# A normed-attention stage whose value products, norm sums and reciprocals are rearranged

## The edit

KᵀV is no longer applied to the queries. For each sequence it is multiplied once, in the set-up, with the output weights (`merge`, kept in `merged` by `keep_merged`), and the output matmul takes `merged` in place of `wos`. To do so `keys` puts out KᵀV transposed. The queries themselves are scaled by the reciprocal lengths. The sum over each head goes to 32 rows (8 of them used) for each quarter of 128 tokens of a unit, so four quarters fill 128 rows by 128 columns. Root, floor and reciprocal work on this tile, and a new step `spread` takes it back to 128 rows by 512 columns by four matmuls with 0/1 matrices (`to_head`). These are set up by a memset and four small DMAs.

```diff
+            sp.wait_ge(blank, 2)
+            for g in range(P // ROWS):
+                sp.dma_start(to_head[g * ROWS:g * ROWS + HEADS, g, :],
+                             a["mask"].rearrange("(h s) f -> h s f", s=HD)[:, 0, :]).then_inc(heads_landed, 16)
...
-                for k in range(DT):
-                    for r in range(DT):
-                        mm = pe.matmul(pm[:, 0, k * D:(k + 1) * D], folded[:, b % DEPTH, r, k * P:(k + 1) * P],
-                                       wkv[:, r, :].rearrange("p (o k f) -> p o k f", o=2, k=DT)[:, :, k, :],
-                                       start=(r == 0), stop=(r == DT - 1))
+                for o in range(2):
+                    for k in range(DT):
+                        for r in range(DT):
+                            mm = pe.matmul(pm[:, 0, (o * DT + k) * P:(o * DT + k + 1) * P],
+                                           wkv[:, r, o * D + k * P:o * D + (k + 1) * P], folded[:, b % DEPTH, r, k * P:(k + 1) * P],
+                                           start=(r == 0), stop=(r == DT - 1))
                 mm.then_inc(key_ready, 1)
...
-                    pe.wait_ge(turned_out_0, NT // 2)
-                pe.matmul(pa[:, :], gm[:, b, k, 0, :], qt[:, n % QTS, :], start=True, stop=True).then_inc(g_ready, 1)
+                    pe.wait_ge(merge_kept, B)
+                pe.matmul(pa[:, :], gm[:, b, 0, k, :], qt[:, n % QTS, :], start=True, stop=True).then_inc(g_ready, 1)
 
             def norms(n):
                 pe.wait_ge(prod_ready, n + 1)
                 if n:
                     pe.wait_ge(norm_ready, n)
                 else:
-                    pe.wait_ge(fold_kept, B)
-                pe.matmul(pn[:, :], mask[:, :], prod[:, n % DEPTH, :], start=True, stop=True).then_inc(n_ready, 1)
-
-            def against_values(n):
-                b, k = n // DT * CH // S, n % DT
+                    pe.wait_ge(merge_kept, B)
+                for g in range(P // ROWS):
+                    mm = pe.matmul(pn[g * ROWS:(g + 1) * ROWS, 0:P], per_head[:, :], prod[:, n % DEPTH, g * P:(g + 1) * P],
+                                   start=True, stop=True)
+                mm.then_inc(n_ready, 1)
+
+            def spread(n):
+                pe.wait_ge(inv_ready, n + 1)
                 if n >= DEPTH:
                     pe.wait_ge(scaled_ready, n - DEPTH + 1)
-                elif n == 0:
+                else:
+                    pe.wait_ge(heads_landed, 16 * (P // ROWS))
                     pe.wait_ge(gm_ready, B)
+                    pe.wait_ge(vb_ready, 1)
+                for g in range(P // ROWS):
+                    mm = pe.matmul(pm[:, n % DEPTH, g * P:(g + 1) * P], to_head[:, g, :], inv[:, n % DEPTH, :],
+                                   start=True, stop=True)
+                mm.then_inc(spread_ready, 1)
+
+            def merge(b):
+                pe.wait_ge(gm_ready, b + 1)
+                if b == 0:
+                    pe.wait_ge(weights_ready, 2)
+                    pe.wait_ge(turned_out_0, NT // 2)
+                elif b == 1:
+                    pe.wait_ge(fold_kept, B)
                 else:
-                    pe.wait_ge(vb_ready, 1)
-                pe.matmul(pm[:, n % DEPTH, :], gm[:, b, k, 1, :], qt[:, n % QTS, :], start=True, stop=True).then_inc(m_ready, 1)
+                    pe.wait_ge(merge_kept, b - 1)
+                for k in range(DT):
+                    mm = pe.matmul((pa, pn)[b % 2][:, k * D:(k + 1) * D], gm[:, b, 1, k, :], wos[:, k, :], start=True, stop=True)
+                mm.then_inc(merge_ready, 1)
...
-                        mm = pe.matmul(py[:, j % DEPTH, t, :], scaled[:, (c * DT + k) % KEPT, col:col + P], wos[:, k, :],
+                        mm = pe.matmul(py[:, j % DEPTH, t, :], scaled[:, (c * DT + k) % KEPT, col:col + P], merged[:, c * CH // S, k, :],
...
+            merge(0)
+            merge(1)
             biases()
+            merge(2)
+            merge(3)
             for n in range(UNITS + 3):
                 if n + 1 < UNITS:
                     project(n + 1)
                 if n < UNITS:
                     against_keys(n)
+                if 1 <= n <= UNITS:
+                    spread(n - 1)
                 if n >= 3:
                     outputs(n - 3)
                 if n < UNITS:
                     norms(n)
-                    against_values(n)
...
-                    act.wait_ge(m_ready, n - QTS + 1)
+                    act.wait_ge(scaled_ready, n - QTS + 1)
...
-                    act.wait_ge(inv_ready, n - DEPTH + 1)
-                act.activation(norm[:, n % DEPTH, :], pn[:, :], ACT.Sqrt).then_inc(norm_ready, 1)
+                    act.wait_ge(floored, n - DEPTH + 1)
+                else:
+                    act.wait_ge(spec_ready, 3)
+                act.activation(norm[:, n % DEPTH, :], pn[:, 0:P], ACT.Sqrt).then_inc(norm_ready, 1)
...
+            dve.memset(per_head[:, :], 0.0).then_inc(blank, 1)
+            dve.memset(to_head[:, :, :], 0.0).then_inc(blank, 1)
...
+            def keep_merged(b):
+                dve.wait_ge(merge_ready, b + 1)
+                dve.tensor_copy(merged[:, b, :, :].rearrange("p k d -> p (k d)"), (pa, pn)[b % 2][:, :]).then_inc(merge_kept, 1)
...
-            def scale(n):
+            def inverse(n):
                 dve.wait_ge(norm_ready, n + 1)
                 if n >= DEPTH:
-                    dve.wait_ge(scaled_ready, n - DEPTH + 1)
-                dve.reciprocal(inv[:, n % DEPTH, :], norm[:, n % DEPTH, :]).then_inc(inv_ready, 1)
-                dve.wait_ge(inv_ready, n + 1)
-                dve.wait_ge(m_ready, n + 1)
+                    dve.wait_ge(spread_ready, n - DEPTH + 1)
+                dve.tensor_scalar(inv[:, n % DEPTH, :], norm[:, n % DEPTH, :], FLOOR, None, ALU.max).then_inc(floored, 1)
+                dve.wait_ge(floored, n + 1)
+                dve.reciprocal(inv[:, n % DEPTH, :], inv[:, n % DEPTH, :]).then_inc(inv_ready, 1)
+
+            def scale(n):
+                dve.wait_ge(spread_ready, n + 1)
                 if n >= KEPT:
                     dve.wait_ge(y_ready, (n // DT - KEPT // DT + 1) * 2)
-                dve.scalar_tensor_tensor(scaled[:, n % KEPT, :], inv[:, n % DEPTH, :], CEIL, pm[:, n % DEPTH, :],
-                                         ALU.min, ALU.mult).then_inc(scaled_ready, 1)
+                dve.tensor_tensor(scaled[:, n % KEPT, :], pm[:, n % DEPTH, :], qt[:, n % QTS, :], ALU.mult).then_inc(scaled_ready, 1)
...
+            for b in range(B):
+                keep_merged(b)
             for n in range(UNITS + 4):
+                if 1 <= n <= UNITS:
+                    inverse(n - 1)
```

More of the change, by code:

```diff
@@ L1168, in gram_attention @@
 def gram_attention(nc, a, X, XT, ident, fwd, inv_dft, spec, room, more):
-    CEIL = 1e12
+    FLOOR = 1e-12
+    ROWS = 32
+    HEADS = P // HD
     QT = S // P
@@ L1190, in gram_attention @@
         folded = spots[:, 5120:6144].rearrange("p (s k f) -> p s k f", s=DEPTH, k=DT)
-        gm = spots[:, 0:2048].rearrange("p (b k o f) -> p b k o f", b=B, k=DT, o=2)
+        gm = spots[:, 0:2048].rearrange("p (b o k f) -> p b o k f", b=B, o=2, k=DT)
         xsum = m.sb("xsum", [P, DT, B])
@@ L1197, in gram_attention @@
         prod = places[:, 1536:2560].rearrange("p (s c) -> p s c", s=DEPTH)
-        norm = places[:, 2560:3584].rearrange("p (s c) -> p s c", s=DEPTH)
-        inv = places[:, 3584:4608].rearrange("p (s c) -> p s c", s=DEPTH)
+        later = places[:, 2560:3584].rearrange("p (s c) -> p s c", s=DEPTH)
+        means = places[:, 3584:4608].rearrange("p (s c) -> p s c", s=DEPTH)
+        norm = later[:, 0, 0:DEPTH * P].rearrange("p (s t) -> p s t", s=DEPTH)
+        inv = later[:, 1, 0:DEPTH * P].rearrange("p (s t) -> p s t", s=DEPTH)
+        merged = places[:, 4608:6656].rearrange("p (b k d) -> p b k d", b=B, k=DT)
+        per_head = m.sb("per_head_n", [P, ROWS])
+        to_head = m.sb("to_head_n", [P, P // ROWS, P])
         scaled = spots[:, 2048:4096].rearrange("p (s c) -> p s c", s=KEPT)
@@ L1220, in gram_attention @@
         csum = m.sb("csum", [P, DT, B])
-        cmean = inv[:, :, :].rearrange("p s (h f) -> p s h f", h=B)
-        kmod = norm[:, :, :].rearrange("p s (h d) -> p (s h) d", d=D)
+        cmean = means[:, :, :].rearrange("p s (h f) -> p s h f", h=B)
+        kmod = later[:, :, :].rearrange("p s (h d) -> p (s h) d", d=D)
         pq = m.ps("pq1", [P, DEPTH, CH])
@@ L1234, in gram_attention @@
         q_ready, q_out, g_ready, prod_ready = m.sem("q_ready_n"), m.sem("q_out_n"), m.sem("g_ready_n"), m.sem("prod_ready")
-        n_ready, norm_ready, m_ready = m.sem("n_ready"), m.sem("norm_ready"), m.sem("m_ready")
+        n_ready, norm_ready, floored = m.sem("n_ready"), m.sem("norm_ready"), m.sem("floored_n")
+        weights_ready, blank, heads_landed = m.sem("weights_ready_n"), m.sem("blank_n"), m.sem("heads_landed_n")
+        merge_ready, merge_kept, spread_ready = m.sem("merge_ready_n"), m.sem("merge_kept_n"), m.sem("spread_ready_n")
```

(10 more changed lines are left out.)

## What the kernel has to compute

```python
def _L1_attn_ref(x, w_qkv, w_out, b_out, norm_g, norm_b):
    EPS = 1e-12
    h = 16
    d = dim // h
    qkv = jnp.einsum('bnm,om->bno', x, w_qkv)
    qkv = qkv.reshape(b, n, 3, h, d)
    q, k, v = [jnp.transpose(qkv[:, :, i], (0, 2, 1, 3)) for i in range(3)]
    dots = jnp.einsum('bhid,bhjd->bhij', q, k)
    norm = jnp.sqrt(jnp.sum(dots * dots, axis=-1, keepdims=True))
    attn = dots / jnp.maximum(norm, EPS) * norm_g + norm_b
    out = jnp.einsum('bhij,bhjd->bhid', attn, v)
    out = jnp.transpose(out, (0, 2, 1, 3)).reshape(b, n, dim)
    return jnp.einsum('bnm,om->bno', out, w_out) + b_out

x = _layernorm(x + _L1_attn_ref(x, ...), axis=-1)
```

## Where the time went without the edit

| | before |
|---|---|
| time, median of 3 runs | 2572.57 us (2563.98 to 2573.71) |
| time of the profiled execution | 2571.63 us |
| its span in the trace | 2569.7 us |
| busy share of the span: PE, DVE, ACT, POOL | 92%, 70%, 53%, 13% |
| mean granted TensorE clock | 0.965 of full speed |

### Profiler output for the unedited kernel

One profiled execution on the slowest core, in us unless ns is written; L12 is line 12 of the kernel. 1 busy time (PEld: TensorE's weight loads), 2 busy tenths in 40 slices (PEclk: granted clock), 3 DMA queues, 4 the chain that ended last, 5 costly groups with the idle time before them and its releaser, 6 DMA issues. The chain is left out here.

```text
span 2569.7 us, 50804 instructions
## 1 busy us (share of the span) xinstructions
PE 2360.7 (92%) x21394; PEld 1435.0 (56%) x21394; DVE 1807.3 (70%) x2926; ACT 1359.0 (53%) x2241; POOL 333.4 (13%) x191
## 2 busy tenths in 40 slices
PE   6999999999999897899999999879978888888887
PEld 3532222222222374577777777756544878878775
DVE  1878888888886184698999989935977254454555
ACT  3467777777777564455445544542323153434343
POOL 4300000000000014000000000002023433242420
PEclk9999999999999998999999999989989799999998
DMA  6533242232400111000000000010013222223220
GB/s 183 146 56 41 26 51 25 35 42 26 50 1 1 32 50 33 0 1 1 1 1 1 1 1 1 1 39 0 1 71 131 63 80 75 79 93 92 94 85 19
DMA packets 84953, 111.03 MB, mean 43 GB/s; under 512 B 19059, under 2 KB 67830, under 8 KB 82166
## 3 DMA queue, kind: packets, MB, share of 16 engines
q1 hardware_dynamic: 84726, 107.79, 17.7%
HBM read 82.19 MB, written 25.17 MB: 42 GB/s over the span
## 5 line engine op out<-in xcount | busy, mean ns | idle before, releaser
L418 DVE TENSOR_REDUCE top<-scores 128x1 f32<-128x1024 f32 x512 | 602.7, 1218 | 120.8 <-PE scores L254 120.7
L401 ACT ACTIVATE XT<-front 128x512 f32<-128x512 f32 x1024 | 552.8, 600 | 155.5 <-PE front L265 142.9
L254 PE MATMUL scores<-ks,qs 96*128 96x512 bf16 x1024 | 342.8, 382 | 17.7 <-DMA ks<-k_parts 12.8
L265 PE MATMUL front<-qs,ks 99*128 99x512 bf16 x1024 | 348.1, 384 | 10.6 <-DMA qs<-top_rows 6.0
L265 PEld LDWEIGHTS front<-qs,ks 99*128 99x128 bf16 x1024 | 97.8, 97 | 326.6 <-ACT XT L401 237.7
L254 PEld LDWEIGHTS scores<-ks,qs 96*128 96x128 bf16 x1024 | 100.3, 98 | 113.2 <-DMA ks<-k_parts 13.2
L1088 DVE SCALAR_TENSOR_TENSOR both<-both,picks,expd 128x1024 f32<-128x1024 f32 x128 | 162.1, 1277 | 0.0
L1008 ACT ACTIVATE act_t<-pw_e 128x1024 f32<-128x1024 f32 x32 | 32.8, 1026 | 234.6 <-PE pw_e L918 234.6
L1081 DVE TENSOR_TENSOR both<-sim 128x1024 f32<-128x1024 f32 x128 | 150.6, 1219 | 0.0
L2018 POOL TENSOR_SCALAR xb<-hot_d,own_k 128x1024 f32<-128x1024 f32 x32 | 121.4, 3795 | 153.0 <-DMA hot_d<-kept_xt 151.5
L979 ACT ACTIVATE expd<-both,shift 128x1024 f32<-128x1024 f32 x128 | 137.8, 1139 | 3.5 <-DVE both L1081 3.1
(11 more groups left out here) (314 smaller groups left out, 3999.3 us busy)
## 6 DMA issues: line engine op xcount, KB each, us to landing
qs<-q_parts SPq DMA_DIRECT2D x96, 128.0 KB, 5.7
ks<-k_parts SPq DMA_DIRECT2D x96, 128.0 KB, 6.2
expert_slot<-in_b_up SPq DMA_DIRECT2D x4, 2048.0 KB, 8.8
expert_slot<-in_a_up SPq DMA_DIRECT2D x4, 2048.0 KB, 10.5
hot_d<-kept_xt SPq DMA_DIRECT2D x128, 64.0 KB, 2.1
expert_slot<-in_route_down SPq DMA_DIRECT2D x4, 2048.0 KB, 12.0
q_parts<-spare SPq DMA_DIRECT2D x16, 384.0 KB, 3.0
k_parts<-spare SPq DMA_DIRECT2D x16, 384.0 KB, 3.1
```

The lines of the kernel that those rows point to most:

```text
L254: mm = pe.matmul(scores[:, slot, half * CH:(half + 1) * CH], qs[0:STACK, u % SLOTS, h, q * P:(q + 1) * P], ks[0:STACK, u % SLOTS, h, half ...
L265: pe.matmul(scores_t[:, n % BANKS, :], ks[0:ROWS, u % SLOTS, h, kb * P:(kb + 1) * P], qs[0:ROWS, u % SLOTS, h, qh * CH:(qh + 1) * CH], sta ...
L401: act.activation(probs[:, t % DEPTH, h, :], scores_t[:, n % BANKS, :], ACT.Exp, scale=float(HD) ** -0.5).then_inc(probs_ready, 1)
L418: dve.tensor_reduce(top[:, n % TOPS:n % TOPS + 1], scores[:, slot, :], AX.X, ALU.max).then_inc(job_read, 1)
```

## On the chip

Change in run time: -0.52%.

| | before | after |
|---|---|---|
| time, median | 2572.2 us (2563.98 to 2573.71, 4 runs) | 2557.99 us (2554.54 to 2559.64, 4 runs) |
| span of the profiled execution | 2569.7 us | 2557.2 us |
| mean granted TensorE clock | 0.965 | 0.966 |

The ratio of after to before is 0.9948, with an interval of 0.9927 to 0.9969: the change makes the kernel about 13 us faster, between 8 and 19 us. The forecast was 7 us.

The account below looks back on a forecast made before the run. VectorE was taken to bound the old loop and TensorE the changed one. About 10 us saved in the loop and 2 at the drain, less 5 for set-up, gave 7 us faster: 2565.5 us, range 2556 to 2575.

Parts of the forecast that it names:

- the mechanism of the loop: Loop: VectorE sets the pace at about 6.23 us a unit; after the change TensorE does, hiding most of VectorE's 35 us saving.
- one term, the drain: Drain behind the loop: the shorter chain was to save about 2 us more.
- the largest term, the loop: Loop of sixteen units: a unit falls from about 6.23 to about 5.6 us, saving about 10 us.
- 3.9 were counted: VectorE's work in a unit after the change: 6.1 - 3.34 + 1.1, about 3.9 us.
- the norms (0.36 us) and the spread (0.89): TensorE in a changed unit: norms 0.26 to 0.48 us, entered as 0.37, and spread 0.94 us.
- 1.72 were counted: TensorE in a changed unit: projection and outputs were each to take 1.72 us, as before.
- Norm sums into 32 rows run beside each other: TensorE in the loop: eight narrow norm records of 33 to 60 ns, 0.26 to 0.48 us a unit.
- The set-up pays 5 us: Set-up ahead of the loop: merges, waits on copies and the memset were to cost 5 us together.
- The case that was put against the forecast: Loop: norms don't overlap (0.94 us), waits stall both engines, unit 6.3 us, kernel 2578 us; chance of slower 0.06.
- 3.4 were counted for them: Set-up: the four merges, 16 records of 256 columns, were to take 3.4 us.
- the 1.5 us for waits on their copies: Set-up: copies that hold the second pair and the first unit were to cost about 1.5 us more.

## Afterwards

### Why the forecast had the right direction and half of the size

The forecast was 7 us faster, from 2572.57 to 2565.5 us, in a range of 2556 to 2575. Measured were 2557.99 us, 8 to 19 us faster by the interval of the ratio (0.9927 to 0.9969). The direction, the range and the mechanism of the loop hold. The sum is half of what the stage shows, mainly because of one term, the drain; and the largest term, the loop, has the right size in part by luck.

The main cause: VectorE's reciprocal of 128x512 paced the stage, and on 128x128 it takes 0.95 us in place of 3.34. With all of the change but a reciprocal over 512 columns the kernel took 2588.39 us beside 2570.22 of the kernel before, timed again with it (ratio 1.0093, 1.0061 to 1.0125), and the stage 226.2 us in place of 194.7. With the merge of values and output weights alone, and the reciprocal as it was, the kernel took 2578.07 us against 2570.22, and the stage 1.4 us more than before. So neither the merge alone nor all of the change without the narrow reciprocal pays. The narrow reciprocal and the spread without the merge were not tried.

Point by point:

- **VectorE bounds the loop, and behind the change TensorE does, with most of VectorE's saving hidden.** Right for the steady loop. Two units took 12.97 us before, 6.49 each, with VectorE busy for 79.32 of 81 us; only from the fourth to the eighth unit did TensorE, at 6.03 us a unit and without a gap, hold the pace in the old kernel too. TensorE is busy for 55.00 of 55 us of the loop after the change. VectorE then needs 4.26 us a unit (40.71 of 55 us, at 5.75 us a unit) where 3.9 were counted, because the forecast divided the stretch of 81 us by 13 reciprocals and it holds 12.5. Taking one more instruction off VectorE in each unit, by moving the floor into ScalarE's root, gave 2559.79 us, no gain, though VectorE's busy time fell from 40.71 to 38.72 us of 55.
- **A unit falls from 6.23 to about 5.6 us, worth 10 us in the loop.** The size is right, in part by luck: the loop from the first to the sixteenth key product went from 90.8 to 80.7 us, 10.1 less, but not by 16 equal savings. The steady unit went from 6.49 to 5.75 us, more than was counted. The first three units, for which no outputs are due yet, gave 3.6 us of the 10.1 (5.34 us each before; 3.98, 4.02 and 4.40 after), the four behind them 0.5, as TensorE held them at 6.03 before, and the last eight 6.0. Inside the unit after the change the norms (0.36 us) and the spread (0.89) came as forecast (0.37 and 0.94). The projection and the outputs take 1.82 us each where 1.72 were counted: the switch to 32 output rows and back costs about 0.1 us on either side, for with norm sums over all 128 rows they take 1.72 and 1.73 us. The Trainium skill (TensorEngine Tiling (Array Packing), section Tiling Modes) says that a change of the tiling mode drains TensorE; the trace agrees, with these 0.1 us, though it doesn't show the drain itself.
- **Norm sums into 32 rows run beside each other.** Right: 53 ns a record. With sums over 128 rows, which follow each other, the kernel took 2565.37 us and a unit 6.09 us. So the narrow rows are worth 0.34 us a unit net, 5.4 us of the result; without them the kernel is hardly ahead of the one before, at a ratio of 0.9985 (0.9971 to 0.9999). The case that was put against the forecast, sums that follow each other and engines that stall each other at 6.3 us a unit, did not come.
- **The set-up pays 5 us.** Nearly right, with one part that did not come: the set-up grew by 3.6 us, which the four merges fill alone (3.4 were counted for them), and the 1.5 us for waits on their copies are not there. The two memsets take 0.57 us of VectorE at the start of the stage.
- **The shorter chain at the drain is worth about 2 us.** This is the step that failed: it was 7.5 us, 26.4 to 18.9 from the sixteenth key product to the next stage. The forecast gave the 2 us without a sum; they are about what one shorter reciprocal leaves behind the new steps. But the last two units' reciprocals both lie in the drain, where TensorE waits for them, and two times 3.34 - 0.95 is 4.8 us. And TensorE's pause of 5.6 us for the last one was followed by a granted clock of 0.60, near the lower of the two levels (1.2 of 2.4 GHz), so that the last 16 output records took 6.25 us. With six unused projections put into that pause of the old kernel the clock stayed full, the records took 3.72 us, and the drain was 2.4 us shorter. So 2.4 of the 7.5 us are shown by that run, and for the other 5.1 the 4.8 of the reciprocals are an estimate from their lengths: smaller terms go both ways, such as 0.9 us of a third reciprocal that reached into the old drain, and the spread (1.0 us) and eight more output records that now stand behind the last reciprocal. The Trainium skill (TensorE: Matmul & The Clock Gate, section HAM oscillation — how this bites in real kernels) describes waits, there for DMAs, between groups of matmuls that make the next group start at the lower clock; the trace agrees, with 0.60 behind the pause and 1.00 when it is filled. Putting the wide reciprocal back in the last two units of the changed kernel alone left the loop at 80.7 us and made the drain 29.1 us, so a long drain needs no backlog of the whole loop. In the old kernel VectorE fell behind TensorE by at most 1.6 us over the loop, by the starts of its reciprocals behind the key products (1.66 us early, up to 3.28 late; the last key product, which no projection precedes, is left aside).

The stage gained 15.6 us, and 1.6 of that lie in its first part, where both kernels do the same work; in eight profiles that part took 74.9 to 77.8 us. The code outside the stage, the same in all, moved by -5.6 us ahead of it and by +8.7 behind it between the two profiles; over eight profiles it took 1672.0 to 1677.6 and 673.4 to 682.1 us. A part of this may be the granted clock: a stretch of 20 us in the cross-attention had 0.74 before and 1.00 after, and 0.74 to 1.00 in six other kernels that don't differ there. So the change is worth about 14 us by the stage, and this lies within the timed 8 to 19 us.

### What to carry to other kernels

Where an engine leads by little, the saving on it is cut off at the next engine's work, so sum the work of both a unit ahead; and price the start and the drain by themselves, for there the units lack steps, and in the drain every step of the last chain stands open. A unit's length is read best from the distance of equal steps, as a count in a stretch takes in cut ones at its ends. A pause of TensorE can cost twice, by its length and by the slower matmuls behind it: behind 5.6 us it cost 2.4 more here, while behind the 1.64 us that were left after the change the clock was full. So a chain that ends in matmuls can gain more from a shorter step ahead of them than that step's own time. When a profile of the whole moves by more than the change can explain, compare the stretches of code that didn't change first: here they moved by 5.6 and 8.7 us in opposite directions.

### What was not expected of the hardware

- Switching from matmuls with 128 output rows to ones with 32 and back cost about 0.1 us on each side (1.82 us against 1.72 and 1.73 for the steps next to them). Together that is a third of what the 32 rows themselves saved (0.53 us a unit).
- The floor of 128x128 takes 0.23 us in the steady loop, but 0.87, 1.47 and 1.69 us in the first three units, where GpSimd is still adding the biases. In the timeline of the kernel after, all three of these floors (DVE) end 0.08 us behind an add of GpSimd (POOL), whatever their length. For the second, 1773.72 + 1.47 is 1775.19, and the add ends at 1772.76 + 2.35 = 1775.11; the third and the two adds are below. The reciprocals behind them keep their 0.95 us.

```profile
1773.72 1.47 DVE L1655 TENSOR_SCALAR xb<-xb 128x128 f32<-128x128 f32 x1
...
1778.12 1.69 DVE L1655 TENSOR_SCALAR xb<-xb 128x128 f32<-128x128 f32 x1
```

The two adds:

```profile
1772.76 2.35 POOL L1283 TENSOR_TENSOR X<-X,Z 128x1024 f32<-128x1024 f32 x1
...
1777.38 2.35 POOL L1283 TENSOR_TENSOR X<-X,Z 128x1024 f32<-128x1024 f32 x1
```

The Trainium skill (SBUF — State Buffer, section SBUF: two separate sides) says that VectorE and GpSimd share a pair of ports: of an instruction of GpSimd and one of VectorE that needs the pair (in a mode that uses two ports, or with two inputs in SBUF), whichever starts first holds it for its whole length. The trace agrees for the floors, with these ends. The mean of the group, 0.44 us, hides these lengths.

- With the reciprocal of 128x512 put into the order of the changed kernel a unit took 7.29 us, more than either engine's work in it (VectorE was busy for 49.60 of 55 us, TensorE for 44.89): the long step lay in a chain between two engines, and each waited for the other.
